# Two cross attentions as one stream of heads each, over stacks of two sequences, in a four-layer transformer kernel

## What was changed

Each stage becomes one block. Before its heads start, only sequences 0 and 1 are projected and split, and loaded as one stack that holds a pair of sequences. The other six are projected between the heads; their splits lie on ScalarE and GpSimd. Parts go to DRAM plain, and six loads lay the rows out. Stacks are cleared by ScalarE, mostly in earlier stages. The byte mask is read as it is. Score banks are 3 (were 2), value banks 1 (were 2). The maxima go from SBUF to the stack directly, issued by ScalarE. Semaphores are cleared by ranges.

```diff
+                for n in range(1, len(numbers) + 1):
+                    if n == len(numbers) or numbers[n] != numbers[n - 1] + 1:
+                        pool.sem_clear(range(numbers[first], numbers[n - 1] + 1))
...
+    stacks(k, "L3", 54, 16 * L, 2, k.attention3)      # stage_fourier
...
             def _(act):
+                clear(k, act, "L3", 0, 0)
                 with act.Fori(0, TURNS) as i:
...
+                clear(k, act, "L3", 1, 0)
...
+    stacks(k, "L2", 99, 8 * L, 3, k.layer2)           # stage_self_attention
...
+            def _(act):
+                for at in range(6):
+                    clear(k, act, "L2", at % 2, at // 2)
...
+def stacks(k, tag, rows, width, ring, memory):
+    k.stack[tag] = tuple([k.sb(f"{tag}_{n}{j}", [P, 2 * width], BF16, memory) for j in range(ring)] for n in ("qs", "ks"))
+    k.cleared[tag] = k.sem(f"{tag}_cleared")
+    k.cleared_from[tag] = 96 if rows > 96 else 0
+def clear(k, act, tag, side, ring):
+    dst = k.stack[tag][side][ring][k.cleared_from[tag]:P, :].bitcast(F32)
+    k.nc.scalar.copy(dst, k.w["zero"][k.cleared_from[tag]:P, 0:1].to_broadcast(list(dst.shape))).then_inc(k.cleared[tag], 1)
...
+    if H > 8:
+        PREPARED = {0: {2: (1, 3), 3: (5, 7)}, 1: {4: (5, 8)}, 2: {5: (5, 8)}, 3: {6: (5, 8)}, 4: {7: (5, 8)}}
+        STACKED = {1: 1, 3: 2, 5: 3}
+    else:
+        PREPARED = {0: {2: (0, 1), 3: (2, 3)}, 1: {4: (2, 3), 5: (4, 6)}, 2: {6: (3, 6)}, 3: {7: (3, 6)}}
+        STACKED = {1: 1, 2: 2, 4: 3}
...
+                def to_stack(m):                      # sync
+                    for n in range(3):
+                        for b in (2 * m, 2 * m + 1):
+                            low_is_here(sp, b) if n == 2 else sp.wait_ge(part_r[n], b + 1)
+                        sp.dma_start(parts_in_dram[m, :, n].rearrange("s p c -> p s c"), parts[m % 2][:, n, :, :, :].rearrange("p s b t -> p s (b t)")).then_inc(parts_out[n], 16)
+                    own_rows(m)
+                    for n in range(3):
+                        sp.wait_ge(parts_out[n], 16 * (m + 1))
+                    for side in range(2):
+                        rows_in(sp, m, side)
...
+                def split(b):                         # gpsimd
+                    pool.wait_ge(part_r[0], b + 1)
+                    nc.gpsimd.tensor_tensor(pair(rest[at]), pair(qk[at]), p[:, 0, :, b % 2, :], ALU.subtract).then_inc(rest_r, 1)
+                    pool.wait_ge(part_r[1], b + 1)
+                    nc.gpsimd.tensor_tensor(p[:, 2, :, b % 2, :], pair(rest[at]), p[:, 1, :, b % 2, :], ALU.subtract).then_inc(part_r[2], 1)
...
+                        nc.vector.scalar_tensor_tensor(qk[b % 2][:, L:2 * L], bank, w[f"{tag}_bk"][:, 0:1], w["mask_bytes"][:, b * L:(b + 1) * L], ALU.add, ALU.mult).then_inc(qk_r, 1)
...
+                if norm:                              # vector
+                    for t in groups_of:
+                        ln_stats(k, order, stream[:, t, :], six[:, t, :], two[:, t, :], lambda ins: ins.then_inc(stats, 1))
+                    normalised(range(0, T))
+                if masked:
+                    mask_parts()
+                for b in range(2):
+                    queries(b)
+                    keys(b)
+                for b in range(2):
+                    first_rests(b)
+                for b in range(2):
+                    first_lows(b)
...
+                def maxima(b, half):                  # scalar
+                    m, c = b // 2, b % 2
+                    act.wait_ge(nt_r, b * 2 + half + 1)
+                    rows = qs[m % RING][R:R + 3, :].rearrange("r (h c t q) -> r h c t q", h=H, c=2, t=T2)
+                    for t in range(T2):
+                        act.dma_start(rows[:, half * HB:(half + 1) * HB, c, t, :], nT[half][c][t:6 * HB:T2, :]).then_inc(nrow[half][c], 16)
...
+                for s in range(B + 2):                # scalar
+                    e, out = s - 1, s - 2
+                    for h in range(H):
+                        if 0 <= e < B and h == SECOND_HALF + 1:
+                            maxima(e, 1)
+                        if s < B and h == min(FIRST_HALF + 2, H - 1):
+                            maxima(s, 0)
...
-    stage_cross_attention(k, "L2", 8, k.y, False, False)
+    stage_cross_attention(k, "L2", 8, k.y, False, False, 6)
```

More of the change, by code:

```diff
@@ L67, in __init__ @@
         self.norms_split = 0
-        self.rest, self.layer2, self.layer1, self.attention1, self.layer0 = (ExitStack() for _ in range(5))
+        self.rest, self.layer2, self.layer1, self.attention1, self.layer0, self.attention3 = (ExitStack() for _ in range(6))
+        self.stack, self.cleared, self.cleared_from = {}, {}, {}
         self.w, self.raw, self.raw_in = {}, {}, {}
@@ L98, in _ @@
             def _(pool):
-                for s in self.sems[since:]:
-                    pool.sem_clear(s)
+                numbers = sorted(s.num for s in self.sems[since:])
+                first = 0
+                for n in range(1, len(numbers) + 1):
+                    if n == len(numbers) or numbers[n] != numbers[n - 1] + 1:
+                        pool.sem_clear(range(numbers[first], numbers[n - 1] + 1))
+                        first = n
         for s in self.sems[since:]:
@@ L706, in stage_fourier @@
     TURNS = B // S
+    k.raw["e3"], k.raw_in["e3"] = [k.sb(f"e3_raw{j}", [P, 2, 512], F32, k.rest) for j in range(4)], k.sem("e3_raw")
+    stacks(k, "L3", 54, 16 * L, 2, k.attention3)
     with ExitStack() as local:
@@ new lines, in stage_cross_attention @@
+    BS, BE, BV, B_OUT, B_MISC = (0, 1, 2), (3, 4), 5, 6, 7
+    PASS = (3, 4, 5, 6)
+    OUT, STEP = 4, H // 4
+    slot_steps = [j * STEP + 1 for j in range(OUT)]
+    FIRST_HALF, SECOND_HALF = (HB + 2, 3) if H > 8 else (HB + 1, 1)
+    if H > 8:
[4 more added lines that the diff above has]
+        STACKED = {1: 1, 2: 2, 4: 3}
@@ new lines, in stage_cross_attention @@
+    MISC, PROJECTED = [], {}
+    for s in range(B + 1):
+        here = {SECOND_HALF: ("max", s - 1, 1), FIRST_HALF: ("max", s, 0)}
+        for b, (q_at, k_at) in PREPARED.get(s, {}).items():
+            here[q_at], here[k_at] = ("q", b, 0), ("k", b, 0)
+            PROJECTED[s, q_at], PROJECTED[s, k_at] = ("q", b), ("k", b)
+        MISC += [here[h] for h in sorted(here) if 0 <= here[h][1] < B]
+    V_AT = [j * STEP + 1 for j in range(GROUPS)]
+    LOADS = ((0, (0, 0, 0)), (3, (1, 1)), (5, (2,))), ((0, (0, 1, 2)), (3, (0, 1)), (5, (0,)))
@@ L1703, in stage_cross_attention @@
-        all_v, val = k.sb(f"{tag}_all_v", [P, NT, P], F32, local), sb("val", [P, T2, H, 32])
-        qs, ks = sb("qs", [P, HL], BF16), sb("ks", [P, HL], BF16)
+        sb = lambda n, s, d=F32, c=1: [k.sb(f"{tag}_{n}{j}", s, d, local) for j in range(c)]
         sem = lambda n: k.sem(f"{tag}_" + n)
         each = lambda n, c: [sem(f"{n}{j}") for j in range(c)]
[L1708 to L1713, removed]
@@ new lines, in stage_cross_attention @@
+        xT, ctxT = sb("xT", [P, NT, P])[0], sb("ctxT", [P, B, L])[0]
+        xn = sb("xn", [P, NT, P])[0] if norm else stream
+        six, two, rstd = (sb(n, s)[0] for n, s in (("six", [P, NT, 6]), ("two", [P, NT, 2]), ("rstd", [P, NT])))
+        qk, rest, parts = sb("qk", [P, 2 * L], c=2), sb("rest", [P, 2 * L], c=2), sb("parts", [P, 3, 2, 2, L], BF16, 2)
+        if masked:
+            mrow, mfloat, mpart = sb("mrow", [B // 2, 2 * L], U8)[0], sb("mfloat", [B // 2, 2 * L])[0], sb("mpart", [B // 2, 3, 2 * L], BF16)[0]
@@ new lines, in stage_cross_attention @@
+        nmax, nrest, nparts = sb("nmax", [P, 2 * H], c=2), sb("nrest", [P, 2 * HB], c=2), sb("nparts", [P, NB, 2 * HB], BF16, 2)
+        nT = [sb(f"nT_{half}", [6 * HB, P], BF16, 2) for half in "ab"]
+        prob = sb("prob", [P, 2, L], c=NP)
+        out32, rden, o, oT = sb("out32", [P, G, L], c=2), sb("rden", [P, H])[0], sb("o", [P, T2, P])[0], sb("oT", [P, L])[0]
+        stats, rs, n0 = k.norms(2 if norm else 0)
+        ctx_in, mask_in, const_in = each("ctx_in", 2), sem("mask_in") if masked else None, each("const_in", RING)
@@ new lines, in stage_cross_attention @@
+        first_rest, first_low, mask_out = sem("first_rest"), sem("first_low"), sem("mask_out") if masked else None
+        parts_out = each("parts_out", 3)
+        stacked, nrow = each("stacked", RING), [each("nrow_a", 2), each("nrow_b", 2)]
+        xn_r, xT_ps, xT_r, proj_ps, qk_r = (sem(n) for n in ("xn", "xT_ps", "xT", "proj_ps", "qk"))
+        part_r, rest_r, biased, mask_r = each("part", 3), sem("rest"), sem("biased"), sem("mask") if masked else None
+        v_ps, v_r, val_r = sem("v_ps"), sem("v"), sem("val")
@@ new lines, in low_is_here, with rows_in @@
+        def low_is_here(eng, b):
+            eng.wait_ge(first_low if b < 2 else part_r[2], b + 1 if b < 2 else b - 1)
+        def rows_in(eng, m, side):
+            r = m % RING
+            for slot, ns in LOADS[side]:
+                dst = (qs, ks)[side][r][slot * D:(slot + len(ns)) * D, :]
```

(205 more changed lines are left out.)

452 lines of the change are left out of this document (162 added, 290 removed).

## The computation

```python
# L2 (x is normed already): d = 16, H = 8
qh = (x @ wq.T + bq)...; kh = (memory @ wk.T + bk)...; vh = (memory @ wv.T + bv)...
a = jax.nn.softmax(jnp.einsum('bhnd,bhmd->bhnm', qh, kh) / jnp.sqrt(jnp.float32(d)), axis=-1)
ca = jnp.einsum('bhnm,bhmd->bhnd', a, vh)...
x = _ln(x + ca @ mha_out_w.T + mha_out_b, ln2_g, ln2_b)
# L3: HEAD_DIM = 8, H = 16, q is layernorm(x)
score = jnp.einsum('bhqd,bhkd->bhqk', qh, kh) / np.sqrt(HEAD_DIM)
score = jnp.where(kv_mask[:, None, None, :], score, jnp.float32(-10000.0))
attn = jax.nn.softmax(score, axis=-1)
x = x + jnp.einsum('bhqk,bhkd->bhqd', attn, vh)... @ Wo.T + bo
```

## Where the time went without the edit

| | us |
|---|---|
| median of 3 runs (1461.71 to 1464.18) | 1463.31 |
| profiled execution, its own time | 1464.97 |
| its span | 1462.7 |
| busy PE, DVE, ACT, POOL | 1104.7, 1052.6, 632.9, 638.0 |

### Profiler output for the unedited kernel

One profiled execution on the slowest core, in us unless ns is written; L12 is line 12 of the kernel. 1 busy time (PEld: TensorE's weight loads), 2 busy tenths in 40 slices (PEclk: granted clock), 3 DMA queues, 4 the chain that ended last, 5 costly groups with the idle time before them and its releaser, 6 DMA issues. The chain is left out here.

```text
span 1462.7 us, 21512 instructions
## 1 busy us (share of the span) xinstructions
PE 1104.7 (76%) x6671; PEld 810.4 (55%) x6674; DVE 1052.6 (72%) x2674; ACT 632.9 (43%) x1486; POOL 638.0 (44%) x752
## 2 busy tenths in 40 slices
PE   3773589999998699999247847431788848799997
PEld 3551356777776577888234525320344436588886
DVE  3547737666667798999857853693677568999987
ACT  1335557666664343443034522111455625354543
POOL 1210127766678395666330026360000057566664
PEclk9886689999999699999768979565799968899999
DMA  4150000000000011111072200018221011101112
GB/s 141 57 204 0 30 1 1 1 2 1 2 1 1 1 47 47 51 44 51 1 232 89 70 1 1 29 60 217 73 53 54 3 58 51 36 30 51 33 33 65
DMA packets 63019, 70.31 MB, mean 48 GB/s; under 512 B 8330, under 2 KB 45203, under 8 KB 62044
## 3 DMA queue, kind: packets, MB, share of 16 engines
q1 hardware_dynamic: 62924, 69.14, 15.5%
HBM read 54.47 MB, written 15.43 MB: 48 GB/s over the span
## 5 line engine op out<-in xcount | busy, mean ns | idle before, releaser
L1228 POOL CAST e_h_high<-e_h 128x512 fp32r<-128x512 f32 x288 | 256.2, 920 | 155.2 <-ACT e_h L1403 152.5
L1294 DVE TENSOR_TENSOR e_h_low<-e_h,e_h_high 128x512 fp32r<-128x512 f32 x288 | 253.4, 937 | 20.8 <-POOL e_h_high L1228 12.5
L1908 ACT ACTIVATE L_prob<-bank 128x512 f32<-128x512 f32 x192 | 112.5, 602 | 127.6 <-PE bank L1948 126.3
L1403 ACT ACTIVATE e_h<-bank,w_L_b 128x512 f32<-128x512 f32 x160 | 108.7, 691 | 116.4 <-PE bank L1427 116.3
L1877 DVE TENSOR_REDUCE L_nmax<-bank 128x2 f32<-128x512 f32 x192 | 123.1, 684 | 26.7 <-PE bank L1938 25.6
L1012 ACT ACTIVATE ca_prob<-ca_sm,ca_mx 128x128 f32<-128x128 f32 (+1 forms) x256 | 113.6, 447 | 58.1 <-DVE ca_mx L940 58.0
L1938 PE MATMUL bank<-L_ks,L_qs 128*128 128x256 bf16 x384 | 81.4, 299 | 58.4 <-DMA L_ks<-L_stack 48.9
L884 POOL TENSOR_SCALAR ca_prob<-ca_prob,ca_rden 128x128 f32<-128x128 f32 x128 | 77.9, 609 | 105.3 <-DVE ca_rden L950 105.3
L1403 ACT ACTIVATE e_h<-bank 128x512 f32<-128x512 f32 x128 | 76.2, 600 | 101.6 <-PE bank L1427 94.2
L885 POOL TENSOR_SCALAR ca_prob<-ca_prob,ca_rden 128x256 f32<-128x256 f32 x128 | 118.7, 928 | 0.0
L1425 PE MATMUL bank<-e_x_high,e_first_high 128*128 128x512 f32 x288 | 115.0, 399 | 1.9 <-ACT e_h L1403 1.9
(11 more groups left out here) (347 smaller groups left out, 2460.9 us busy)
## 6 DMA issues: line engine op xcount, KB each, us to landing
e_gate_row<-e_gate_rows SPq DMA_DIRECT2D x64, 256.0 KB, 3.1
L_stack<-L_parts SPq DMA_DIRECT2D x48, 256.0 KB, 3.6
e_raw<-in_L_W SPq DMA_DIRECT2D x20, 256.0 KB, 3.4
L_qs<-L_stack SPq DMA_DIRECT2D x8, 432.0 KB
L_ks<-L_stack SPq DMA_DIRECT2D x8, 432.0 KB
L_qs<-L_stack SPq DMA_DIRECT2D x8, 396.0 KB
L_ks<-L_stack SPq DMA_DIRECT2D x8, 396.0 KB
e_raw<-in_L_up_w SPq DMA_DIRECT2D x8, 256.0 KB, 6.2
```

Source lines behind the costliest of these rows:

```text
L1228: nc.gpsimd.tensor_copy(h_high[n % 2][:, c, :], h[n % 2][:, c, :]).then_inc(high_r, 1)
L1294: nc.vector.tensor_tensor(h_low[n % 2][:, c, :], h[n % 2][:, c, :], as_f32(h_high[n % 2][:, c, :]), ALU.subtract).then_inc(low_r, 1)
L1403: nc.scalar.activation(h[n % 2][:, c, :], k.bank[UPS[(4 * n + c) % NU]][:], act_fn, bias=w["L3_b1"][:, u:u + 1] if bias else 0.0).then_inc ...
```

## Expected

The sixteen-head stage was taken as bound by preparation first, then by the stream of heads. Terms: -47 (earlier start) + 3 (sixteen-head loss) + 0 (eight-head stage) - 4 (clearing) + 3 (second clear) = -45, so 1418 us, range 1396 to 1437.

## Measured

The edit cost 3.8% of the run time.

The kernel after takes 1518.74 us (median of 4 runs, 1516.36 to 1521.83), before 1463.31. The ratio is 1.0381 [1.0366, 1.0396]: 55 us slower, where 1418 was forecast.

What follows compares the result with a forecast made beforehand.

Steps and rivals of the forecast that it cites:

- Only one pair is prepared first, so the sixteen-head stage's heads start 47 us sooner: Start of the sixteen-head stage: preparing two sequences first brings the first maxima after about 29 us, 47 less than before.
- 13 us for writing and loading one stack: Sixteen-head stage, before its first maxima: writing and loading one stack takes 13 of the about 29 us.
- the work ahead of it: Sixteen-head stage: statistics and half the norm some 6 us, mask parts 3, turning, projecting and splitting 7.
- Stalls of about 8 us in the eight-head stage, which would stay about even: Eight-head stage: first maxima perhaps 15 us sooner, second stack stalls about 8, slots lose 7; term 0.
- The stream of the sixteen-head stage loses only 3 us: Sixteen-head stage: with other sequences' projections between heads, three score banks and one value bank, 3 us are lost.
- Clearing semaphores by ranges saves 4 us ahead of the Fourier part: Ahead of the Fourier part: clearing by ranges takes some 4 of the 8.6 us of idle time.
- ScalarE's second clear costs 3 us again: End of the Fourier part: ScalarE's second clear gives back about 3 us.
- The way to the other side, six late stacks of 8 us or more, 1470: Both stages: late second and third stacks, six stalls of 8 us or more, slower slots, 1470 us; slower had chance 0.04.

## Afterwards

### Why the prediction was wrong

The prediction was 1418 us, 45 faster than before; measured were 1518.74, 55 slower. Its sign was wrong and its range (1396 to 1437) missed.

**The main cause of the slowdown: the loads of the stacks are cut into transfers that the DMA carries badly.** A pair's rows are laid out by six transfers. Two of them repeat the same query rows, three and two times, and two more fill only 16 partitions in the eight-head stage and 8 in the sixteen-head stage. The first load so made took 20.8 us in the eight-head stage and 24.7 in the sixteen-head stage from issue to the first scores. TensorE waited 96.1 us for stacks where it had waited 48.9, and for small transfers of the heads' maxima, issued beside such loads, up to 9.4 us at a time. With the parts stored in the order of the stack and one load per side, and the rest of the change as it is, these loads took 9.0 and 13.0 us and the kernel 1453.59 us: 65 less than with the change, and 0.8% faster than before. With these loads cut into pieces again, without any repeated row, it took 1500.06. With the change's loads but every query copy by its own transfer it took 1483.37, with only the middle copies apart 1504.02. The old kernel given nothing but loads with repeats took 1528.37 instead of 1463.44, part of it by an odd shape of that edit.

The two stages answer differently. The eight-head stage took 178.7 us with the change, 151.8 with every query copy apart and 151.7 with one load per side. There loading the repeated rows cost the 27 us, and joining all rows gains nothing more, though cutting both sides into pieces costs again (169.1). The sixteen-head stage took 242.1, 238.0 and 210.7 us, and 235.2 with both sides in pieces. There nearly all is gained only when the pieces are joined.

Two parts make up that cause, the first shown, the second in part argued. First, engines: in the tail of the repeated loads about three of 16 DMA engines worked (share 0.18) and moved 61 GB/s. The Trainium skill, page "DMA: Bandwidth & Descriptors", section "Why a DMA increments its semaphore by 16 and not by 1", states that a transfer uses the largest number of engines, up to 16, that divides the slowest dimension of both sides, and that each of them posts a completion write. The trace agrees to the packet: by that rule the repeated loads have 3 and 2 engines, the pieces 16 or 8. The three query transfers of a pair then have 21 engines in all with eight heads and 13 with sixteen, so that setting all query copies apart should add 4 x (6 x 16 - 21) + 4 x (6 x 8 - 13) = 440 small packets, and those under 512 B went from 7771 to 8211. Second, pieces, and perhaps their few partitions: with every query copy apart, 66 to 82 GB/s went through where a query transfer fills 8 partitions and 145 where it fills 16, though 0.53 to 1.06 of the engines were busy; one load over 96 and 48 partitions moved 131 to 197. The Trainium skill, page "SBUF — State Buffer", section "Door 1: The DMA port swizzle (why [64,N] ≈ [32,N])", states that bandwidth hangs on how many of 16 ports the partitions of one transfer reach, four neighbours sharing one; its section "Can I just issue two DMAs to hit both halves?" adds that two transfers aren't fused. The traces agree in the order; by the page's 435 GB/s for all ports an estimate would be 54 GB/s for 8 and 109 for 16 partitions, less than the 66 to 105 and 129 to 145 measured, and the measurement decides. So ports alone don't give these rates. Cutting also raises the number of transfers, and a piece of 8 rows leaves half of the engines idle (share 0.50 in the kernel of pieces); no run varied one of the three alone, so what makes the pieces slow stays open.

**Point by point.**

- *Only one pair is prepared first, so the sixteen-head stage's heads start 47 us sooner:* right in its mechanism, but it was 34. They started 42 us after the stage's start instead of 76, and 34 us after it with the one-transfer loads, where 29 was forecast.
- *13 us for writing and loading one stack:* this is the step that failed. In the sixteen-head stage writing and loading took 29.1 us (1003.99 to 1033.06), while the work ahead of it took 12.4 where 16 was forecast. The old kernel loads 99 or 54 rows by one transfer, which takes 5.3 and 8.1 us from issue to the first scores; the new transfers' shape was left out of the estimate, and their load alone took 20.8 and 24.7 us. Nor did the sum have a term for the later loads of the sixteen-head stage, which cost 12 to 15 us at each of three handovers.
- *Stalls of about 8 us in the eight-head stage, which would stay about even:* it lost 51.3 us. With one-transfer loads it still lost 24.3, so 27 of them are the loads. There the first scores come 13.4 us sooner than before (754.72 for 768.15), yet the first output is added 47.0 us after them instead of 25.3. TensorE waits 4.3 us on ScalarE, which splits the next pair between its heads, then 3.1 us on the second stack and over 5 us twice on maxima issued in the same microsecond as stack loads. Undisturbed slots, too, take 10.2 us there where they took 9.6. That the moved work and the new slots cost these 24 us is read from the trace; no run took either away alone, so the parts stay open.
- *The stream of the sixteen-head stage loses only 3 us:* undisturbed slots were in fact faster, 16.3 us for 17.8, but handovers between pairs cost 12 to 15 us each. Hence that stage ended 4 us longer in all, where 44 less was forecast; with one-transfer loads it was 27.6 shorter than before, with waits of 3.9 to 4.9 us at the handovers. A handover costs more than its wait: the slots around the last two took 24.3 and 23.0 us, and in the 6.6 us after the last wait the granted clock was 0.62, between its two levels (1.2 and 2.4 GHz), where an undisturbed slot has 1.00.
- *Clearing semaphores by ranges saves 4 us ahead of the Fourier part:* right, 8.61 us became 5.22.
- *ScalarE's second clear costs 3 us again:* it did not. The Fourier part took 20.4 us where it took 20.3, since that clear ended with VectorE's last addition.
- *The way to the other side, six late stacks of 8 us or more, 1470:* the right mechanism, with a price too small. After the first loads TensorE stalled six times for 8.0 to 13.8 us, four times on a stack and twice on maxima, and the first loads alone took 20.8 and 24.7 us.

### What to carry to other kernels

A load is priced by its shape and not by its bytes alone: the same eight-head stack took 9 us by one transfer per side, 14 in pieces of 16 partitions and 21 with repeated rows. Where the layout of a destination repeats rows, don't repeat them inside a transfer. Repeating them in the writes and loading in one transfer over all partitions was best in the sixteen-head stage (210.7 us, against 238.0 with every query copy apart). In the eight-head stage it gained nothing over separate copies (151.7 against 151.8): there the first load was 3.4 us shorter, but twelve writes instead of three delayed it by nearly 3 us. When preparation is cut to a single pair, the loads' latency moves onto the path, at the start and at each new pair, so what was hidden before must be measured for the new transfers first.

### What the runs showed of the hardware

- Loads whose source repeats rows by a stride of zero ended in a tail with about three of 16 DMA engines busy (share 0.18), at 61 GB/s, some 20 each.
- A high share of busy DMA engines doesn't mean a high rate. A share of 0.77 moved 82 GB/s where each query transfer fills 8 partitions, and a share of 0.76 moved 197 where one transfer fills 96.
- Small transfers issued within about 5 us of such loads were late: with the loads of the change the maxima made TensorE wait 8.0 and 9.4 us, where the kernel before waited 7.6 us for them in all.
